# Stores of three quarters of D beside the last weight chunk, split last additions, and sums reordered in a conditional adapter

## The edit

- Stores: batches 0 and 1, and four rows of batch 2, are stored with their first three quarters of D, then with the last quarter; the other rows of batch 2 and all of batch 3 as whole rows.
- The unit (batch 2, rows 4 to 7, third quarter of D) moves from POOL's units to DVE's, behind the last group; POOL has 19 units, DVE 14.
- After the last chunk's sums, PE turns half of the last unit of x, then the last group, then the other half; before it was a unit of `up`, the last group, then x.
- The last group is added in two pairs of operations, batch 0 and then batches 1 to 3, each with its own release of PE.
- Between the matrices, and in the steps behind it, some turns of x and `down` units stand at other places, and two filler matmuls of `keep_busy` fall away in the last turn.

```diff
--- before.py
+++ after.py
@@ -55,31 +55,32 @@
 EARLY = 3
 UNITS = [(b, i, 4, q * QD, QD) for q in range(2) for b in range(EARLY) for i in range(0, I, 4)]
 UNITS += [(3, i, 2, 0, HALF) for i in range(0, 4, 2)]
-UNITS += [(b, i, 4, 2 * QD, QD) for b in range(EARLY) for i in range(0, I, 4)]
+UNITS += [(b, i, 4, 2 * QD, QD) for b in range(EARLY) for i in range(0, I, 4)][:-1]
 UNITS += [(0, 0, 2, 3 * QD, QD), (0, 2, 2, 3 * QD, QD), (0, 4, 4, 3 * QD, QD)]
-UNITS += [(b, i, 4, 3 * QD, QD) for b in range(1, B - 1) for i in range(0, I, 4)]
+UNITS += [(1, i, 4, 3 * QD, QD) for i in range(0, I, 4)] + [(2, 0, 4, 3 * QD, QD)]
+UNITS += [(2, 4, 4, 2 * QD, QD), (2, 4, 4, 3 * QD, QD)]
 UNITS += [(3, 0, 4, 2 * QD, QD), (3, 0, 4, 3 * QD, QD)] + [(3, i, 1, 0, D) for i in range(4, I)]
 UP_UNITS = len(UNITS)
 BANK_COLS = 2 * HALF
-POOL_UNITS = 20
+POOL_UNITS = 19
 UP_RING = 3
 
 
 
-EARLY_TURNS, EARLY_DOWNS = 4, 3
-TURN_AT = {0: 4, 1: 5, 2: 6, 3: 7, 4: 8, 5: 9, 8: 10, 9: 11, 10: 12, 12: 13, 28: 14}
-DOWN_AT = {0: 3, 1: 4, 2: 5, 3: 6, 4: 7, 5: 8, 7: 9, 8: 10, 10: 11, 11: 12, 14: 13}
+EARLY_TURNS, EARLY_DOWNS = 5, 3
+TURN_AT = {0: 5, 1: 6, 3: 7, 4: 8, 5: 9, 7: 10, 8: 11, 10: 12, 12: 13, 28: 14}
+DOWN_AT = {0: 3, 1: 4, 2: 5, 3: 6, 5: 7, 6: 8, 7: 9, 9: 10, 10: 11, 12: 12, 14: 13}
 assert list(TURN_AT.values()) == list(range(EARLY_TURNS, DOWN_UNITS - 1))
 LATE = (DOWN_UNITS - 2, DOWN_UNITS - 1)
 assert list(DOWN_AT.values()) == list(range(EARLY_DOWNS, LATE[0]))
-UP_COUNT = {9: 1, 11: 1, 12: 1, 13: 1, 14: 1, 15: 1, 17: 1, 18: 1, 19: 1, 20: 1, 21: 1, 22: 1, 23: 2,
+UP_COUNT = {9: 1, 11: 2, 12: 1, 13: 1, 15: 1, 17: 1, 18: 1, 19: 1, 20: 1, 21: 1, 22: 1, 23: 2,
             25: 2, 26: 1, 27: 2}
 UP_AT, UP_BEFORE_LAST = {}, 0
 for _t, _n in UP_COUNT.items():
     UP_AT[_t] = list(range(UP_BEFORE_LAST, UP_BEFORE_LAST + _n))
     UP_BEFORE_LAST += _n
-UP_BEFORE_DOWN = {LATE[0]: POOL_UNITS + 6, LATE[1]: POOL_UNITS + 8}
-assert UP_BEFORE_LAST == POOL_UNITS - 1
+UP_BEFORE_DOWN = {LATE[0]: POOL_UNITS + 7, LATE[1]: POOL_UNITS + 9}
+assert UP_BEFORE_LAST == POOL_UNITS
 
 
 BANK_USE = [("x", m) for m in range(2 * EARLY_TURNS)]
@@ -87,7 +88,7 @@
     if _t in TURN_AT:
         BANK_USE += [("x", 2 * TURN_AT[_t]), ("x", 2 * TURN_AT[_t] + 1)]
     BANK_USE += [("up", e) for e in UP_AT.get(_t, ())]
-BANK_USE += [("up", UP_BEFORE_LAST), ("x", 2 * LATE[1]), ("x", 2 * LATE[1] + 1)]
+BANK_USE += [("x", 2 * LATE[1]), ("x", 2 * LATE[1] + 1)]
 BANK_USE += [("up", e) for e in range(POOL_UNITS, UP_UNITS)]
 USE_OF = {use: k for k, use in enumerate(BANK_USE)}
 
@@ -95,9 +96,10 @@
 
 
 
-STORES = [(b, slice(0, I), slice(0, HALF)) for b in range(3)] + [(3, slice(0, 4), slice(0, HALF))]
-STORES += [(0, slice(i, i + 2), slice(HALF, D)) for i in range(0, 4, 2)] + [(0, slice(4, I), slice(HALF, D))]
-STORES += [(b, slice(i, i + 4), slice(HALF, D)) for b in range(1, 3) for i in range(0, I, 4)] + [(3, slice(0, 4), slice(HALF, D))]
+STORES = [(b, slice(0, I), slice(0, 3 * QD)) for b in range(2)] + [(2, slice(0, 4), slice(0, 3 * QD))]
+STORES += [(0, slice(0, 4), slice(3 * QD, D)), (0, slice(4, I), slice(3 * QD, D))]
+STORES += [(1, slice(i, i + 4), slice(3 * QD, D)) for i in range(0, I, 4)] + [(2, slice(0, 4), slice(3 * QD, D))]
+STORES += [(2, slice(4, I), slice(0, D)), (3, slice(0, 4), slice(0, D))]
 STORES += [(B - 1, slice(i, i + 1), slice(0, D)) for i in range(4, I)]
 
 
@@ -344,14 +346,18 @@
             def add_last_group():
 
                 g, d = 2 * GROUPS - 1, slice(D - D // GROUPS, D)
-                total = wu_b[:, :, d].rearrange("p b (s c) -> p c s b", c=C)
                 base = base_u[:, d].rearrange("p (s c) -> p c s", c=C)
                 parts = gt[:].rearrange("p c (s a b) -> p c s a b", s=SQ, b=B)
                 dve.wait_ge(g_turned, g + 1)
-                nc.vector.tensor_tensor(total, parts[:, :, :, 1], base.unsqueeze(3).to_broadcast([P, C, SQ, B]),
-                                        ALU.add).then_inc(part1_added, 1)
-                dve.wait_ge(part1_added, 1)
-                nc.vector.tensor_tensor(total, parts[:, :, :, 0], total, ALU.add).then_inc(last_added, 1)
+                for n, batches in enumerate((slice(0, 1), slice(1, B))):
+                    count = batches.stop - batches.start
+                    total = wu_b[:, batches, d].rearrange("p b (s c) -> p c s b", c=C)
+                    nc.vector.tensor_tensor(total, parts[:, :, :, 1, batches],
+                                            base.unsqueeze(3).to_broadcast([P, C, SQ, count]), ALU.add
+                                            ).then_inc(part1_added, 1)
+                    dve.wait_ge(part1_added, n + 1)
+                    nc.vector.tensor_tensor(total, parts[:, :, :, 0, batches], total, ALU.add
+                                            ).then_inc(last_added, 1)
 
             def turn(it):
                 for u in range(TURN_CHUNKS):
@@ -481,8 +487,8 @@
             store_group(GROUPS - 3)
             copy_group(GROUPS - 2, (GROUPS - 2) % 2)
             copy_x_unit(0)
+            store_group(GROUPS - 2)
             copy_x_unit(1)
-            store_group(GROUPS - 2)
             copy_group(GROUPS - 1, (GROUPS - 1) % 2)
             store_group(GROUPS - 1)
             copy_x_unit(2)
@@ -490,6 +496,7 @@
             copy_down(0)
             copy_x_unit(3)
             copy_down(1)
+            copy_x_unit(4)
             copy_down(2)
             for t in range(STEPS - 2):
                 if t % 4 == 2:
@@ -504,7 +511,6 @@
                 for e in UP_AT.get(t, ()):
                     copy_up(e)
             copy_group(2 * GROUPS - 1, 1)
-            copy_up(UP_BEFORE_LAST)
             copy_x_unit(LATE[1])
             for j in LATE:
                 copy_down(j)
@@ -556,8 +562,6 @@
                     add_group(t // 4)
                 for e in UP_AT.get(t, ()):
                     finish_unit(e)
-            for e in range(UP_BEFORE_LAST, POOL_UNITS):
-                finish_unit(e)
             add_bu(LATE[1])
 
         @block.tensor
@@ -629,11 +633,11 @@
                     if low == 0 and later(it, 1):
                         pe.wait_ge(g_ready, 2 * it + n - 1)
                     if isinstance(it, int) and c == CHUNKS - 1:
+                        turn_x_unit(1)
                         sum_last(CHUNKS, u, acc[n])
                         continue
                     if isinstance(it, int) and c == CHUNKS - 2:
                         turn_x_unit(0)
-                        turn_x_unit(1)
                         turn_down_group(GROUPS - 2, 0)
                     sum_chunk(c + 1, low, u, acc[n])
                     if u == 3 and is_first(it):
@@ -655,7 +659,7 @@
                             pe.wait_ge(base_d_summed, 1)
                         if not (isinstance(it, int) and it == TURNS - 1):
                             turn_down_group(2 * it, 0)
-                    if not is_first(it) and not (isinstance(it, int) and u == LOWS):
+                    if not is_first(it) and not (isinstance(it, int) and u):
                         keep_busy(1 if u % LOWS == 0 else 2)
 
             def wait_bank(kind, n):
@@ -708,8 +712,8 @@
                 b, rows, cols = unit_at(e)
                 if cols.stop > max([unit_at(before)[2].stop for before in range(e)], default=0):
                     pe.wait_ge(group_added, min(cols.stop * GROUPS // D, GROUPS - 1))
-                    if cols.stop == D:
-                        pe.wait_ge(last_added, 1)
+                if cols.stop == D:
+                    pe.wait_ge(last_added, 1 if b == 0 else 2)
                 if downs_for(e) > max([downs_for(before) for before in range(e)], default=0):
                     pe.wait_ge(down_ready, downs_for(e))
                 wait_bank("up", e)
@@ -727,6 +731,7 @@
             down_unit(0)
             turn_x_unit(3)
             down_unit(1)
+            turn_x_unit(4)
             down_unit(2)
             for t in range(STEPS - 2):
                 g = GROUPS + t // 4
@@ -746,9 +751,9 @@
                     up_unit(e)
 
             sum_last(2 * CHUNKS + len(LAST_K) - 1, slot_u(CHUNKS - 1), acc[1])
-            up_unit(UP_BEFORE_LAST)
+            turn_x(2 * LATE[1])
             turn_up_group(2 * GROUPS - 1)
-            turn_x_unit(LATE[1])
+            turn_x(2 * LATE[1] + 1)
             first = POOL_UNITS
             for j in LATE:
                 for e in range(first, UP_BEFORE_DOWN[j]):
```

## The program it belongs to

```python
B, L, D, N, H = 4, 1024, 512, 128, 128
dWd = ((h @ Wdd.T + bdd) * 0.1).reshape(B, N, D)    # Wdd is [N*D, H], 33.5 MB
dWu = ((h @ Wdu.T + bdu) * 0.1).reshape(B, D, N)    # Wdu is [D*N, H], 33.5 MB
down = relu(einsum('bld,bnd->bln', x, Wd + dWd) + bd)
up = einsum('bln,bdn->bld', down, Wu + dWu) + bu
out = x + up                                        # all fp32, x is [B, L, D]
```

## The kernel as it stood

| | |
|---|---|
| time, median of 3 runs | 209.62 us (209.51 to 209.62) |
| the profiled execution | 209.74 us, its span 207.9 us |
| granted TensorE clock over the span | 0.982 |
| PE, DVE, POOL, ACT busy | 84%, 74%, 36%, 28% |
| DMA | 85.12 MB, mean 409 GB/s, in 15161 packets, 8235 of them under 2 KB |
| chain of waits, by engine | PE 54%, DMA 31%, DVE 11% |
| stores | three of 1 MB, seven of 512 KB, six of 256 KB |

### Its profile

How to read it: one execution, slowest core, us unless ns; L and a number is a source line. 1 busy time by engine, 2 the same in 40 slices (tenths; PEclk the granted TensorE clock), 3 DMA queues, 4 the chain that set the end, 5 groups by cost and what they waited for, 6 DMA issues and landing times.

```text
span 207.9 us, 3169 instructions
## 1 busy us (share of the span) xinstructions
PE 174.4 (84%) x1290; PEld 105.6 (51%) x1290; DVE 154.6 (74%) x62; ACT 57.4 (28%) x103; POOL 74.1 (36%) x58
## 2 busy tenths in 40 slices
PE   1044498779797979989899998899999999998992
PEld 0010053424252425858586684567673765668970
DVE  2368997898999999934476495849999999984553
ACT  2000105111111111425254453264442454434000
POOL 2000000000000000445365883576758669698000
PEclk9998869999999999999999999999999999999999
DMA  6999999999999999999999999999999999999987
GB/s 215 426 419 432 419 438 419 432 426 432 426 432 426 432 422 403 418 437 429 418 426 430 433 411 416 440 432 426 429 422 432 419 435 411 405 386 376 362 300 286
DMA packets 15161, 85.12 MB, mean 409 GB/s; under 512 B 1062, under 2 KB 8235, under 8 KB 10284
## 3 DMA queue, kind: packets, MB, share of 16 engines
q1 hardware_dynamic: 15136, 84.94, 99.1%
q10 hardware_dynamic: 12, 0.00, 0.0%
HBM read 76.55 MB, written 8.39 MB: 409 GB/s over the span
## 4 chain that ended last, share of the span: by engine, by line
PE 54%; DMA 31%; DVE 11%; ACT 1%; issue 1%; SPq 0%; DVEq 0%
DMA w<-in_L_cond_Wdd_dram 24%; PE acc L580 18%; PE dn L694 14%; DVE w L336 11%; PE bank L718 10%; PE bank L683 7%; DMA w<-in_L_cond_Wdu_dram 7%; PE gt L594 1%; PE bank L624 1%; PE gt L597 1%; PE gt L610 1%; ACT g_rows L413 1%; ACT down L463 0%; DVE xs L388 0%; ACT xt L455 0%
## 5 line engine op out<-in xcount | busy, mean ns | idle before, releaser
L336 DVE STREAM_TRANSPOSE w<-w 128x4096 f32<-128x4096 f32 (+1 forms) x38 | 142.4, 3763 | 38.2 <-DMA w<-in_L_cond_Wdu_dram 24.7
L580 PE MATMUL acc<-w,st 128*32 128x512 f32 (+1 forms) x608 | 65.6, 559 | 22.8 <-DVE w L336 22.4
L528 POOL TENSOR_TENSOR xs<-xs,bu_all 128x1024 f32<-128x1024 f32 x16 | 37.8, 2368 | 103.0 <-PE bank L683 103.0
L580 PEld LDWEIGHTS acc<-w,st 128*32 128x32 f32 x608 | 16.5, 112 | 57.1 <-issue 33.6
L718 PE MATMUL bank<-wu_b,down 128*128 128x128 f32 (+2 forms) x224 | 32.1, 294 | 1.0 <-issue 0.6
L694 PE MATMUL dn<-xt,wd_b 128*128 128x256 f32 x128 | 30.8, 384 | 1.6 <-ACT down L463 0.9
L718 PEld LDWEIGHTS bank<-wu_b,down 128*128 128x128 f32 x224 | 27.6, 191 | 8.3 <-issue 5.8
L535 POOL TENSOR_TENSOR xs<-up_s,xs 128x512 f32<-128x512 f32 x20 | 25.4, 1283 | 10.2 <-ACT up_s L473 10.2
L694 PEld LDWEIGHTS dn<-xt,wd_b 128*128 128x128 f32 x128 | 23.0, 190 | 5.9 <-issue 2.3
L413 ACT ACTIVATE g_rows<-acc 128x512 f32<-128x512 f32 x16 | 9.6, 598 | 46.9 <-PE acc L580 46.9
L455 ACT ACTIVATE xt<-bank 128x512 f32<-128x512 f32 x32 | 17.3, 596 | 11.6 <-PE bank L683 11.6
(11 more groups left out here) (34 smaller groups left out, 41.0 us busy)
## 6 DMA issues: line engine op xcount, KB each, us to landing
w<-in_L_cond_Wdd_dram SPq DMA_DIRECT2D x15, 2048.0 KB, 13.1
w<-in_L_cond_Wdu_dram SPq DMA_DIRECT2D x15, 2048.0 KB, 20.9
xs<-in_x_dram SPq DMA_DIRECT2D x8, 1024.0 KB, 21.6
out_dram<-xs SPq DMA_DIRECT2D x7, 512.0 KB, 5.5
out_dram<-xs SPq DMA_DIRECT2D x3, 1024.0 KB, 20.0
w<-in_L_cond_Wdd_dram SPq DMA_DIRECT2D x4, 512.0 KB, 13.3
w<-in_L_cond_Wdu_dram SPq DMA_DIRECT2D x4, 512.0 KB, 16.8
out_dram<-xs SPq DMA_DIRECT2D x6, 256.0 KB, 3.0
```

Of the source, the lines that this page charges most:

```text
L336: nc.vector.transpose(part, part).then_inc(w_turned, 1)
L528: nc.gpsimd.tensor_tensor(xs[:, b, i0:i0 + UNIT_I], xs[:, b, i0:i0 + UNIT_I], bu_pair, ALU.add).then_inc(bu_added, 1)
L580: last = nc.tensor.matmul(a[TILE * place:TILE * (place + 1), k0 * SIDE:k1 * SIDE] .rearrange("p (k l) -> p k l", l=SIDE), st[:, r, low * T ...
```

## Timing with the edit

Run time went up by 0.64%.

The changed kernel takes 210.83 us against 209.60 us of the kernel before, run beside it: a ratio of 1.0064, 95% interval 1.0053 to 1.0075. It is 1.23 us slower; 209.4 us had been predicted.

What follows compares the result with a forecast made beforehand. The loads were taken to bound the kernel up to the last chunk, then DVE, with PE setting the end behind it. The sum was 209.62 - 0.2 = 209.4 us, with stores at nothing; range 208.7 to 210.1 us.

Steps and rivals of the forecast that it cites:

- DMA follows rather than leads: Stores at the end: DMA, full to 200 us and at a share of 0.85 after, was not expected to set the time.
- The remaining work is the same, and so is the last store, 3.0 us: Behind the last chunk: PE's remaining work was to stay unchanged, and the last store to take 3.0 us as before.
- The way to slower: One 1 MB store of batch 3 before the last four: end 0.8 us later, 210.3 us; chance of slower 0.24.
- The gain of 0.2 us from the last group: PE behind the last chunk: it was to reach the old point at about 189.65 instead of 189.83 us, 0.2 us gained.
- DVE sets the last chunk's end: Last chunk: DVE turns five pieces without a gap in 8.95 us, so moving stores off its side gives nothing there.
- The reordering between the matrices: The stretch between the matrices lies under the loads, so its changes were priced at nothing.
- The packets are fewer: Stores: the same bytes were to go in fewer, larger packets, except for the last quarters of 512 bytes.
- the stores start later: Stores were to start later, since three quarters of D need more of POOL's units; no time was charged.

## Afterwards

### Why the prediction was wrong

The prediction was 209.4 us, a gain of 0.2 us, with a range of 208.7 to 210.1; the kernel took 210.83 us, against 209.60 us before.

**The main cause** is one store. The lower half of D of four rows of batch 3, 512 KB, used to be stored early; the change holds it back and stores it together with its upper half, behind an addition that ends at 201.3 us, just ahead of the last four stores. What is moved from 202 us on grows from 1.60 to 2.10 MB, at 340 to 400 GB/s, while the last addition stays at 204.7 to 204.9 us. With this half alone put back early, the changed kernel took 209.85 us, 0.98 us less, or 0.9 us by the ratios to the kernel before (1.0021 instead of 1.0064); with this part alone made to the kernel before, that took 210.30 us, 0.80 us more than the 209.50 us beside it. With all stores put back and all else as changed, the time was 209.49 us against 209.47 us.

**"DMA follows rather than leads" failed, and it is the step that made the sign wrong.** By it the stores were put at nothing in the sum. It was read from a share of 0.85 in a slice of 5 us. In slices of 1 us from 200 us on that is 1.05, then 0.51 and 0.63, then 1.06 and 1.02, and 1.04 in the slice after: a hole, and behind it a saturated stretch up to 206.7 us in which more bytes take more time. Bytes that had gone out before the hole cost nothing; the change moved 0.50 MB across it. At the 385 to 389 GB/s of that stretch they are an estimated 1.3 us. From 202 to 204 us the changed kernel moves 0.2 MB more than the kernel before (385 and 401 GB/s against 214 and 354), which is 0.56 us given back: in the first of these slices DMA is also less idle (shares of 0.91 and 0.63), in the second, full in both, whole rows of 8 KB go faster than rows of 1 KB. The full rate ends at 207.5 us instead of 206.7.

**"The remaining work is the same, and so is the last store, 3.0 us" failed for the same reason.** The 3.0 us were the median of all six stores of 256 KB; the last one took 2.6 us before. It went to 3.2 us, and was issued at 205.4 instead of 204.9 us. The issue ahead of it held the queue for 1.02 instead of 0.33 us, until 204.9 us; what the queue did for the 0.4 us after that is not shown. In the kernel before with batch 3's first rows as one late store, that issue took 1.01 us as well, and the last one followed at once, at 204.9 us. The Trainium skill ("DMA: Bandwidth & Descriptors", section "Anatomy of one DMA — SWDGE (gpsimd) path") has, for transfers issued from GpSimd, a fixed part of about 2.0 us and the bytes at 436 GB/s; for 256 KB that is an estimate of 2.6 us, which agrees with the 2.6 us of the last store before, though SP issues these, and not with the 3.2 us after, where more stands ahead of it.

**The way to slower was the right one, but mis-sized and given too little.** The prediction named this very store, with a backlog, and priced it at 0.8 us, ending at 210.3 us (its own terms give 210.2), above the top of its range, 210.1; slower had a chance of 0.24. The part alone did cost 0.80 us, but the prediction gave no working for its 0.8, so that they agree is in part luck. In the whole change the store is 0.9 to 0.98 us, and about 0.4 us more come from the rest of the new list of stores: with batch 3's half back early the ratio is still 1.0021 (1.0006 to 1.0036).

**The gain of 0.2 us from the last group was not there.** The prediction had a half turn of x fit under ACT's copy of the last group, the group turned at about 188.0 us, which is 0.47 us behind that copy, and the long block of `up` begin at 188.7 us. The half turn did fit: the copy ended at 187.35 us and the turn of the group began at 187.40. But this turn took 0.66 us, so it ended 0.71 us behind the copy: the 0.24 us between that and 0.47 are the whole gain. The two short additions took 0.27 and 0.28 us, as estimated. The block began at 188.78 us, near the 188.7, but only because the chunk ahead had landed 0.18 us earlier. From DVE's first piece to its last addition it is 27.01 us after (177.04 to 204.05) and 26.99 before (177.22 to 204.21).

**What held:** DVE sets the last chunk's end (five pieces in 8.95 us, before and after). The reordering between the matrices, together with the split additions, is worth nothing: with only the stores put back the ratio is 1.0002 (0.9987 to 1.0016). The packets are fewer (13337 against 15161), and the stores start later, the first at 178.4 instead of 167.3 us, without hurting the loads.

**Other explanations, tested:** not the number of bytes at large: 512 KB of batch 2, released near 197.9 us, put back early, gave 210.77 us, no gain, as the hole ahead of 202 us only grew. Not the shape of the one large store: cut into two of 512 KB behind the same addition, the time rose to 211.35 us; had its size been the cause, it would have fallen.

**Open:** where the last 0.4 us come from. Two runs differ in the list of stores alone: the changed kernel with batch 3's half back early (209.85 us) and with all the old stores back (209.49 us). From 202 us on both move 1.6 MB, and the last addition ends at 204.74 and 204.83 us, so it is not bytes behind the hole. But the last store, issued at 204.8 and 204.9 us, lands 2.8 us after its issue in the first and 2.3 in the second, and their spans are 208.0 and 207.6 us. Part of that may be a remainder: a rate of 25 GB/s goes on after the full rate has ended, until about 207.1 us in the first and 206.9 in the second. It is a sixteenth of 393 GB/s, and would be one engine of the sixteen. The kernel before has it too, up to 207.2 us, so it does not belong to the new list alone, and its share in the time was not measured apart. The last quarters, in rows of 512 bytes, move at 293 to 319 GB/s, where the kernel before moves 362 to 366, but DMA is empty behind them at 201 us even with the half back early.

### What to carry to other kernels

Look at the DMA share behind the last load in slices of 1 us, and find the last moment at which it has a hole: in this kernel bytes released behind it cost time, at about the full rate, and bytes ahead of it did not as long as the hole stayed. Joining two stores into one of whole rows gives them a better rate, but it holds the earlier one back until the later one's data is ready; near the end, send early whatever is ready early. The Trainium skill ("DMA: Bandwidth & Descriptors", "Rules for kernel authors") asks for 1 MiB or more per DMA for bandwidth; the rate agrees here (one store of 1 MB in whole rows was 0.5 us faster than two of 512 KB in rows of 1 KB behind the same addition), but the time of the kernel does not, as the join held back 512 KB and cost 0.8 us by itself.

### What the runs showed of the hardware

- With 512 KB more waiting ahead of it, the issue of a store of 256 KB on SP's queue took 1.02 us instead of 0.33 us. The last store started 0.4 us later and landed 3.2 us after its issue instead of 2.6; with batch 3's half back early and an issue of 0.33 us it started at 204.8 us and landed 2.8 us after.
- One store of 1 MB in whole rows (packets of 8 KB) moved 0.79 MB from 202 to 204 us (385 and 401 GB/s, shares of 0.91 and 0.99). Two of 512 KB behind the same addition, in rows of 1 KB, moved 0.57 MB in these two us (233 and 340 GB/s, shares of 0.69 and 1.02).
